# Attention batches of a pre-norm block: where the first scores, the latents and the weighted sums stand in the order of the work

### What does this kernel compute?

```python
# D = 128, H = 16, HD = 64, LD = 32, E = 8
def attn(x):                                   # x already layer-normalized
    q = einsum('bld,dhk->blhk', x, Wq)
    latent = einsum('bld,dc->blc', x, Wkv_down)
    k = einsum('blc,chk->blhk', latent, Wk_up)
    v = einsum('blc,chk->blhk', latent, Wv_up)
    a = einsum('bqhd,bkhd->bhqk', q, k) / sqrt(64)
    a = softmax(where(causal, a, -big), axis=-1)
    y = einsum('bhqk,bkhd->bqhd', a, v)
    return einsum('bqhd,hdo->bqo', y, Wout)

def ffn(x):                                    # x already layer-normalized, 8192 tokens
    logits = x @ gate_w.T + gate_b
    logits = logits * rsqrt(mean(logits**2) + eps) * rms_w
    g = max(softmax(logits / 0.5))
    norm_g = g / (g + 1e-6)
    h = gelu(einsum('nd,edh->neh', x, w1) + b1)
    y = einsum('neh,ehd->ned', h, w2) + b2
    return (y * norm_g).sum(over experts)

x = x + attn(layernorm(x))
x = x + ffn(layernorm(x))
```

### Which lines change?

- The query-major scores of head group 0 of batch i+2 and the key-major scores of head group 0 of batch i+1 are made in the step of batch i, between the denominators of groups 0 to 2 and of group 3. Their maxima and their exponentials move into that step too.
- All `weigh` matmuls of a batch stand together at the end of its step; latents, queries and their rests are spread between the score groups before them. Batch i+3's transposed input is made in the step of batch i, one step earlier, in `banks[1]`.
- The two stacked copies of a query's high part lie on adjacent rows and are written by one transfer per head group; with one more per head group for the low part that makes 8 transfers for 12. The two small transfers of the maxima go from ACT's queue to the sync engine's.
- The low part of the latents is no longer a VectorE subtraction. TensorE adds a product with a selection matrix (`less_high`) to the latents in PSUM and ScalarE copies the result. Latents by token are made from the stacked latents with the selection `both`, two matmuls per batch, in place of two fp32 products with the input.

```diff
                 def stack_q(b, r, u):
 
 
-                    for k, src, done in ((0, q_hi, q_hi_done), (2, q_hi, q_hi_done), (1, q_lo, q_lo_done)):
-                        sp.wait_ge(done, 2 * b + 2)
-                        for t in range(NG):
-                            sp.dma_start(Qs[u][k * C:(k + 1) * C, G * t:G * t + G, :].bitcast(F32),
-                                         src[t * C:(t + 1) * C, :, :].bitcast(F32)).then_inc(q_stacked[u][t], 16)
+                    sp.wait_ge(q_hi_done, 2 * b + 2)
+                    for t in range(NG):
+                        sp.dma_start(Qs[u][0:2 * C, G * t:G * t + G, :].rearrange("p h q -> p (h q)").bitcast(F32),
+                                     q_hi[t * C:(t + 1) * C, :, :].rearrange("c j q -> c (j q)").bitcast(F32).unsqueeze(1).to_broadcast(
+                                         [C, 2, G * L])).then_inc(q_stacked[u][t], 16)
+                def stack_low(b, r, u, some):
+
+                    sp.wait_ge(q_lo_done, 2 * b + 2)
+                    for t in some:
+                        sp.dma_start(Qs[u][2 * C:KS, G * t:G * t + G, :].bitcast(F32),
+                                     q_lo[t * C:(t + 1) * C, :, :].bitcast(F32)).then_inc(q_stacked[u][t], 16)
+
+                def stack_m(b, r, u):
+
...
+                stack_m(0, 0, 0)
 
                 def step(i, r, u, ahead):
                     if later(i, 1):
                         spread_sums(i - 1)
                     if ahead >= 2:
                         stack_q(i + 2, *turn(r, u, 2))
+                        stack_low(i + 2, *turn(r, u, 2), (0,))
+                    if ahead:
+                        stack_m(i + 1, *turn(r, u, 1))
+                    if ahead >= 2:
+                        stack_low(i + 2, *turn(r, u, 2), range(1, NG))
                 batches(sp, step)
                 spread_sums(B - 1)
 
...
                 def step(i, r, u, ahead):
                     if ahead == 1:
                         rsqrt_var(0, 0)
-                    if ahead >= 2:
-                        low_xT(i + 2)
                     mask_probs(i, 0, u)
                     sum_probs(i, 0, u)
                     mask_probs(i, 1, u)
+                    sum_probs(i, 1, u)
                     if later(i, 1):
                         divide(i - 1)
                     mask_probs(i, 2, u)
-                    sum_probs(i, 1, u)
                     sum_probs(i, 2, u)
                     mask_probs(i, 3, u)
+                    if ahead >= 3:
+                        low_xT(i + 3)
...
                 def copy_xT(b):
                     act.wait_ge(xT_ready, b + 1)
-                    act.activation(xT_hi[:, :], banks[0][:, 0:L], ACT.Copy)
-                    act.activation(xnT[:, :], banks[0][:, 0:L], ACT.Copy).then_inc(xT_copied, 1)
+                    act.activation(xT_hi[:, :], banks[1][:, 0:L], ACT.Copy)
+                    act.activation(xnT[:, :], banks[1][:, 0:L], ACT.Copy).then_inc(xT_copied, 1)
+
+                def copy_tokens(u):
+                    return act.activation(Ln[u][:, :, :].rearrange("p s c -> p (s c)"), banks[1][:, L:L + QT * C], ACT.Copy)
 
                 def high_latents(b, u):
                     act.wait_ge(lat_ready, b + 1)
-                    act.activation(Ls[u][0:KS, :], banks[0][0:KS, 0:L], ACT.Copy)
-                    act.activation(Ln[u][:, :, :].rearrange("p s c -> p (s c)"), banks[0][:, L:L + QT * C],
-                                   ACT.Copy).then_inc(lat_hi_done, 1)
-
-                def high_queries(b, before):
+                    ins = act.activation(Ls[u][0:KS, :], banks[1][0:KS, 0:L], ACT.Copy)
...
+                    ins.then_inc(lat_hi_done, 1)
+
+                def low_latents(b, u):
+                    act.wait_ge(lat_rest, b + 1)
+                    act.activation(Ls[u][0:2 * C, :], banks[1][0:2 * C, 0:L], ACT.Copy).then_inc(lat_lo_done, 1)
+
...
+                def high_half(b, k):
+                    act.wait_ge(q_ready, 2 * b + k + 1)
+                    act.activation(columns(q_hi, k), banks[k][:, :], ACT.Copy).then_inc(q_hi_done, 1)
+
+                def low_half(b, k):
+                    act.wait_ge(q_rest, 2 * b + k + 1)
+                    act.activation(columns(q_lo, k), banks[k][:, :], ACT.Copy).then_inc(q_lo_done, 1)
...
                 def step(i, r, u, ahead):
-                    if ahead >= 2:
-                        copy_xT(i + 2)
-                    exps(i, 0, u)
-                    if ahead == 1:
-
-                        act.wait_ge(ffn_in, 32)
-                        act.activation(w1_hi, w1_raw[:, :, :], ACT.Copy).then_inc(w_hi_done, 1)
+                    exps(i, 1, u)
                     if not ahead:
                         high_x(0, 0)
                     if ahead >= 2:
                         high_latents(i + 2, (u + 2) % NBUF)
-                    exps(i, 1, u)
-                    if ahead == 1:
+                        low_latents(i + 2, (u + 2) % NBUF)
+                        stacks_gone(turn(r, u, 1))
+                        high_half(i + 2, 0)
+                    elif ahead:
+                        act.wait_ge(lat_ready, B + 1)
+                        copy_tokens((u + 1) % NBUF).then_inc(lat_hi_done, 1)
+                        act.wait_ge(ffn_in, 32)
+                        act.activation(w1_hi, w1_raw[:, :, :], ACT.Copy).then_inc(w_hi_done, 1)
+                    exps(i, 2, u)
+                    if ahead >= 2:
+                        high_half(i + 2, 1)
+                        low_half(i + 2, 0)
+                        low_half(i + 2, 1)
+                    elif ahead:
                         act.activation(w2_hi, w2_raw[:, :, :], ACT.Copy).then_inc(w_hi_done, 1)
                         act.wait_ge(small_done, 1)
-                    if ahead >= 2:
-                        high_queries(i + 2, turn(r, u, 1))
-                    exps(i, 2, u)
-                    copy_o(i, 0)
-                    copy_o(i, 1)
                     exps(i, 3, u)
+                    if ahead >= 3:
+                        copy_xT(i + 3)
                     if not ahead:
 
...
-                    copy_o(i, 2)
-                    if ahead:
-                        stack_m(i + 1, *turn(r, u, 1))
-                    copy_o(i, 3)
+                    for t in range(NG - 1):
+                        copy_o(i, t)
+                    if ahead:
+                        exps(i + 1, 0, (u + 1) % NBUF)
+                    copy_o(i, NG - 1)
                 batches(act, step)
 
 
                 for u in range(NBUF):
                     ins = dve.memset(Ls[u][KS:P, :].bitcast(F32), -1.0)
                 ins.then_inc(ones_set, 1)
+                dve.memset(less_high[:, :].bitcast(F32), 0.0).then_inc(select_zeroed, 1)
                 def token_stats(piece, load, first, n):
 
                     dve.wait_ge(x_in[load], 16)
...
+                                  ALU.subtract).then_inc(wlat_done, 1)
                 token_stats(0, 0, 0, FIRST)
                 dve.wait_ge(consts, 1)
                 dve.tensor_scalar(neg_ident[:, :], ident[:, :], -1.0, None, ALU.mult).then_inc(neg_ready, 1)
+                dve.wait_ge(select_zeroed, 1)
+                dve.tensor_scalar(twice(less_high)[:, :, 1], ident[:, 0:2 * C:2], -1.0, None, ALU.mult).then_inc(select_ready, 1)
+                dve.tensor_tensor(both[:, :], ident[:, 0:2 * C:2], ident[:, 1:2 * C:2], ALU.add).then_inc(select_ready, 1)
                 dve.wait_ge(rstd_done, 1)
                 normalize(0)
                 normalize(1)
...
                 def step(i, r, u, ahead):
                     if later(i, 1):
                         invert_sums(i - 1)
-                    for t in range(NG):
-                        if ahead:
-                            maxima(i + 1, t)
-                        if t == 0 and not later(i, 1):
-                            for p in range(3):
-                                late_stats(p)
-                        if t == 0 and ahead >= 2:
-                            low_latents(i + 2, (u + 2) % NBUF)
-                        if t == 1 and ahead == 1:
-                            small_weights()
-                        if t == 2 and ahead == 2:
-                            chunk_stats(0, 0)
...
-                    if later(i, 1):
-                        residual(i - 1)
-                    if ahead:
-                        split_max(i + 1, *turn(r, u, 1))
+                    if ahead:
+                        maxima(i + 1, 1)
...
+                    if ahead:
+                        maxima(i + 1, 2)
                     if ahead >= 3:
                         if later(i, NBUF):
                             dve.wait_ge(rstd_done, 5)
                         normalize(i + 3)
...
+                    if ahead:
+                        maxima(i + 1, 3)
+                    else:
+                        low_weights(1)
+                    if later(i, 1):
+                        residual(i - 1)
```

(202 more changed lines are left out.)

130 lines of the change are left out of this document (52 added, 78 removed).

### What does the profiler show before the change?

How to read it: one execution, slowest core, us unless ns; L and a number is a source line. 1 busy time by engine, 2 the same in 40 slices (tenths; PEclk the granted TensorE clock), 3 DMA queues, 4 the chain that set the end, 5 groups by cost and what they waited for, 6 DMA issues and landing times. The chain is left out here.

```text
span 1021.7 us, 25463 instructions
## 1 busy us (share of the span) xinstructions
PE 967.5 (95%) x7886; PEld 785.7 (77%) x7886; DVE 765.4 (75%) x3211; ACT 673.3 (66%) x1053; POOL 522.5 (51%) x483
## 2 busy tenths in 40 slices
PE   5499999999999999999999977999999999999997
PEld 4478788777778787787778755888888888888886
DVE  4688877787878788787778775677777777777775
ACT  3146456565656566565656555688888888888886
POOL 2138757575766667575757646433333333333330
PEclk9579989999999999999999988899999999999999
DMA  9634545444454635454454510000000000000000
GB/s 274 149 76 117 128 106 129 118 118 120 116 130 107 143 105 137 113 122 119 118 121 118 136 44 21 1 11 11 11 10 21 10 10 10 10 10 10 11 11 21
DMA packets 55152, 80.57 MB, mean 79 GB/s; under 512 B 9828, under 2 KB 40580, under 8 KB 55108
## 3 DMA queue, kind: packets, MB, share of 16 engines
q1 hardware_dynamic: 51892, 78.96, 30.7%
q10 hardware_dynamic: 3216, 1.07, 0.4%
HBM read 7.64 MB, written 4.19 MB: 12 GB/s over the span
## 5 line engine op out<-in xcount | busy, mean ns | idle before, releaser
L563 DVE CUSTOM_DVE_ANT_0 scores_q<-scores_q,mask 128x128 f32<-128x128 f32 x1008 | 323.3, 392 | 38.2 <-PE scores_q L868 29.9
L655 DVE TENSOR_TENSOR Qstack<-probs,Qstack 128x512 fp32r<-128x512 f32 x256 | 176.8, 691 | 91.9 <-ACT probs L511 90.5
L963 PE MATMUL bank<-Qstack 128*128 128x512 f32 x768 | 219.1, 394 | 4.6 <-DVE Qstack L655 4.5
L452 ACT ACTIVATE probs<-scores_k 128x1536 f32<-128x1536 f32 x126 | 183.1, 1453 | 59.0 <-PE scores_k L883 58.3
L328 POOL TENSOR_SCALAR_AFFINE_SELECT probs<-probs 128x512 f32<-128x512 f32 x256 | 158.3, 642 | 54.7 <-ACT probs L452 52.1
L963 PEld LDWEIGHTS bank<-Qstack 128*128 128x128 f32 x768 | 144.2, 189 | 38.6 <-issue 6.3
L509 ACT ACTIVATE Qstack<-scores_q,b_col 128x512 fp32r<-128x512 f32 x192 | 132.3, 689 | 45.0 <-PE scores_q L956 30.0
L563 DVE DVE_READ_ACCUMULATOR2_ANT qmax<- 128x1 f32 x1024 | 141.7, 138 | 0.7
L442 ACT ACTIVATE O<-bank 128x256 f32<-128x256 f32 x128 | 45.9, 382 | 130.1 <-PE bank L897 122.3
L511 ACT ACTIVATE probs<-scores_q,b_col 128x512 f32<-128x512 f32 x192 | 130.8, 681 | 0.0
L956 PE MATMUL scores_q<-q_hi,Qstack 128*128 128x512 f32 x384 | 123.9, 404 | 0.0
(11 more groups left out here) (160 smaller groups left out, 1746.3 us busy)
## 6 DMA issues: line engine op xcount, KB each, us to landing
Qstack<-q_hi SPq DMA_DIRECT2D x256, 128.0 KB, 2.3
Qstack<-q_lo SPq DMA_DIRECT2D x128, 128.0 KB, 2.3
rdb<-rden SPq DMA_DIRECT2D x128, 128.0 KB, 2.1
out<-probs SPq DMA_DIRECT2D x16, 256.0 KB, 2.3
w_raw<-in_L_ffn_w SPq DMA_DIRECT2D x1, 1024.0 KB, 10.8
X<-in_L_attn_x_bld SPq DMA_DIRECT2D x1, 768.0 KB, 6.7
probs<-in_L_attn_Wq SPq DMA_DIRECT2D x1, 512.0 KB, 4.2
probs<-in_L_attn_Wout SPq DMA_DIRECT2D x1, 512.0 KB, 8.0
```

What stands on the lines that cost most here:

```text
L452: act.activation(Pr[(NG * u + t) % PR][:, 0:PG], bank[:, :, :].rearrange("p a q -> p (a q)"), ACT.Exp).then_inc(exp_done, 1)
L563: ins = dve.tensor_tensor_reduce(part, part, late, 1.0, MASKED, ALU.add, ALU.max, qmax[:, G * t + j, min(a_, 1):min(a_, 1) + 1])
L655: dve.tensor_tensor(h_lo[k % NH], hid[k % NH], h_hi[k % NH].bitcast(F32), ALU.subtract).then_inc(hlo_done, 1)
L963: ins = pe.matmul(sum_banks[u][:, :], ws[:, k, :], hs[k % NH], start=(k == 0 and m == 0), stop=(k == HC - 1 and m == 2))
```

### How long did it take before?

| | |
|---|---|
| time, median of 3 runs | 1020.43 us (1019.98 to 1021.99) |
| profiled execution: time / span | 1023.46 us / 1021.7 us |
| PE, PE weight load (PEld) busy | 967.5 us (95%), 785.7 us (77%) |
| DVE, ACT, POOL busy | 765.4 us (75%), 673.3 us (66%), 522.5 us (51%) |
| `Qstack<-q_hi` transfers, issue to landing | 256 issues of 128 KB, median 2.3 us |
| `Qstack<-q_lo` transfers, issue to landing | 128 issues of 128 KB, median 2.3 us |
| `rdb<-rden` transfers, issue to landing | 128 issues of 128 KB, median 2.1 us |
| maxima (L563) | 1008, mean 392 ns |
| exponentials (L452) | 126 in the batches, mean 1453 ns |
| inversion of the denominators (L580) | 32, mean 1757 ns |

### What happened to the run time?

The edit cost 8.0% of the run time.

The changed kernel took 1103.12 us (median of 4 runs, 1096.96 to 1104.88) against 1020.2 us: a ratio of 1.080, with a 95% interval of 1.0755 to 1.0844. It is 83 us slower. The ratios in this document leave out the one execution that was in a slower state of the chip (1157.06 us, of scores_back). All of the loss is in the attention half. The inversion of the denominators runs once a batch and marks the batches. In the two profiled executions, which are 79 us apart, the first one starts at 86.03 us (before: 72.30), the last at 707.98 us (before: 627.63), and behind the last one the rest takes 392.7 us (before: 394.1). So 13.7 us are lost ahead of the first batch's denominators, 66.6 us over the 31 batches that follow, and 1.4 us are won back.

What follows compares the result with a forecast made beforehand. In the attention half TensorE and VectorE, neither full, hand work back and forth. Terms of up to 3.4 us a batch, less a new wait of some 2 us, were put at 0.5 us net, 15 us over some 29 batches: 1005 us (988 to 1021).

Steps and rivals of the forecast that it cites:

- Neither is full: Attention half: neither TensorE nor VectorE is full; VectorE is busy 80%, about 14.0 us of each 17.57 us batch.
- VectorE and TensorE hand the work back and forth: Attention half: VectorE waits 3.5 us a batch for TensorE or ScalarE; TensorE waits for maxima and inverted denominators.
- The terms of up to 3.4 us a batch: VectorE's waits of 1.28, 0.83 and 0.92 us and the 0.42 us latent subtraction, to be filled, removed or shrunk.
- of some 2 us: Weighing block at the batch's end: VectorE has about one group of maxima there, so a new 2 us wait.
- about even: TensorE's work: one small product more and two fp32 products in a cheaper form, no net size given.
- The transfer queue: Sync queue: low stacks and maxima in a row, but four issues fewer at about 0.63 us each.
- The way to a slower kernel: Transfers landing before scores amid the sums: 0.8 us more wait a batch, about 1029 us; slower by over 0.2%: 0.16.
- Start stays: The start, like the feed-forward half, was to keep its time; no change in us.

Runs made afterwards that it cites:

- scores_back: The changed kernel with only the query-major scores of head group 0 and their maxima put back to the head of the next step; 1142.82 us.

### Why was the prediction wrong?

The kernel became 83 us slower (1103.12 us against 1020.2); the forecast was 15 us faster. The main cause: the new order puts the landing of transfers and new hand-offs between engines inside the sequence of TensorE, which works in order and had next to no idle time. Per batch its idle time rose from 0.36 to 2.16 us and the batch from 17.60 to 19.88 us; the other 0.48 us is more busy time. The loss has two parts, with the runs that show them:

1. **The paired stack transfers, about 37 us.** One transfer now writes both copies of a query's high part. With each of these 256 KB transfers made as two of 128 KB again, and all else as in the changed kernel, it took 1066.05 us. Leaving the pairs and only issuing the low part of head group 0 behind two of them in place of four gave 1070.37 us. The change halves the issues for the high part but does not get the data there sooner: four pairs take 3.83 us to issue, where eight single transfers took 5.02 us, yet the pairs land in 5.0 us (median) where the single ones took 2.3, and the low part that is queued behind them needs 5.6 us (one batch; 2.3 us before). The scores that now stand in the middle of the sums need that low part. TensorE works in order, so everything behind them waited too, 1.2 us in each batch, and the wait closed a loop through the exponentials to the next batch's copies.

2. **The new order on a TensorE that had no time to give, about 46 us.** This is the 1066.05 us without any wait for a transfer against 1020.2. In the profiled executions, 39.3 us apart, the first denominators come 12.1 us later, the batches after the first take 29.4 us more and the rest 2.3 us less. The forecast took VectorE's waiting, 3.5 us of each 17.6 us batch, for time that could be won. It could not. With the maxima of the kernel before cut to 64 columns, which takes 4 us of a batch off VectorE, a batch still took 17.58 us. Shortening VectorE's part alone did not shorten a batch. TensorE was idle for only 0.36 us of each batch of the kernel before: 391.84 of 400 us busy stood in the profile. As far as busy time can be read so, another order of the same matmuls could win at most that, some 11 us in 31 batches. The new order gave TensorE new hand-offs instead: for the normalized input (0.5 us a batch), for the last maxima (0.3), for ScalarE's copies of the low queries (0.3 where they come last), and for exponentials. Its idle time rose to 1.09 us a batch without the pairs and 2.16 us with them, its busy time to 17.54 and 17.72 us. Of the 46 us, 12.5 came back when only the normalization was moved to where VectorE waits (1053.51 us). The trace of that kernel divides the rest: the first denominators come 11 us later than in the kernel before, and the batches after the first take 20 us more in all. Which single hand-off is behind those 20 us is not settled. Moving the early scores up took TensorE's waits for the normalized input and the last maxima nearly away, other waits came in their place, and the time stayed (1064.4 us).

Point by point:

- **"Neither is full"** was wrong for TensorE: it was busy for 391.84 of 400 us, 98%, in the profile before. **"VectorE and TensorE hand the work back and forth"** was right, and more evenly than it was meant. With half of the projection of the kernel before left out, TensorE's busy time became 0.8 us a batch shorter and the time stayed at 1019.9 us, because the last maxima then came 0.76 us too late. With the maxima over 64 columns a batch stayed the same too. So a gain would need both paths shortened; no run here did that.
- **The terms of up to 3.4 us a batch** were the step that failed: waits of VectorE of 1.28, 0.83 and 0.92 us and a subtraction of 0.42 us were added up as time that a batch could lose. The wait of 1.28 us before the inversion did go, and so did the subtraction with its 0.83 us and the 0.92 us at the fourth group (a wait of 0.7 us at the third came for it). But they were slack of VectorE, not terms of the period. A sum of one engine's waits is no gain while another engine is 98% busy.
- **The new wait "of some 2 us" in the block of weighing** was seen rightly and sized too small: VectorE waits 4.48 us there in the batch at 300 us, and 3.7 us with two transfers for each pair.
- **TensorE's work as "about even"** was too low by 0.48 us a batch (busy 17.24 to 17.72 us, with 187 matmuls a batch in both); as busy time also holds latency, no run says whether that is work.
- **The transfer queue** was booked as a gain of four issues at 0.63 us. The issue time did fall; the landing time, which was not in the sum, rose.
- **The way to a slower kernel** that the forecast named had one of the two mechanisms right: transfers that land late in the middle of the sums. It gave them 0.8 us a batch and 1029 us in all. They measured about 1.2 us a batch at the scores alone, with 37 us in all, and the loss from the order was missing from it.
- **"Start stays"** did not hold: the first inversion came at 86.03 us against 72.30. The scores and key-major scores of the next batches now stand ahead of the first batch's last sums; that this is the reason is not shown by a run of its own. In both kernels TensorE has a granted clock of 0.50 from 30 to 60 us, its level of 1.2 GHz, after waits for loads and copies (5.6 us at once for the query weights before, 8.1 us in the changed kernel); from 60 to 90 us it has 0.78 in the changed kernel and 0.98 before. The clock does not account for the late start: with the early scores moved up and the pairs split it was 1.00 from 30 to 60 us, and the first inversion still came at 83.72 us.

The Trainium skill, "Perfetto Trace Analysis", section "Identifying the Most-Contended Engine", holds that matmul busy time is no good measure of how close a kernel is to its roofline, and says to work on the engine with the highest occupancy first. In place of matmul busy time it names, among others, the busy share of the weight loads. In the profile before that was 79% (316.62 of 400 us), level with VectorE's 80%, and the runs agree with a tie: neither 4 us a batch less on VectorE nor 0.8 us less on TensorE made a batch shorter. The forecast read VectorE's share alone.

### What carries over to other kernels?

Before moving work to fill one engine's waits, take work off that engine in a trial that keeps everything else; if the time does not move, its waits are slack and cannot be won while the other engines' work stays as it is. Do the same for the other engine: here neither trial moved a batch, so two paths were level, and a new order would have to shorten both. A wait that it adds inside the sequence of an in-order engine without idle time can come back in nearly its full length in every batch (1.2 us of wait removed here, and a batch 1.05 us shorter). Fewer and larger transfers are a gain only if what is queued behind them is not needed sooner: count the time to landing of the last one that is waited for, not the issues, and issue first what is needed first.

### What did the runs show of the hardware?

- **A transfer that writes each source row to two adjacent rows** (256 KB) took 5.0 us to land and held up the queue (issues of 0.58, 0.60, 1.05 and 1.47 us in a row); two of 128 KB to alternating rows landed in 2.8 us each, at about 0.6 us per issue. The kernel with the pairs was 37 us slower. The output's transfers, also of 256 KB but each row written once, landed in 2.3 us in the same execution, which speaks against the size alone; but they go to another place and stand in a later, emptier stretch, and no run has a 256 KB stack transfer without doubled rows. The Trainium skill, "DMA: Bandwidth & Descriptors", section "Rules for kernel authors", advises to coalesce many small transfers into one large one, and calls those under 64 KB mostly overhead. These were above that size. At 128 KB against 256 KB, with others queued behind, the measurement goes the other way here.
- **The same VectorE operation took twice as long in another place.** The normalization of 128x128 took 347 ns (median) in the kernel before and 780 ns in the changed order (with the pairs split into single transfers). There the first of a batch's two runs beside GpSimd's multiplication of two SBUF operands and the second beside its masking of probabilities: 911 and 665 ns in the batch at 303 us. Moved behind the split of the maxima, with the early scores moved up too, GpSimd was idle beside 35 of 44 (beside the others for some 20 ns), and all 44 took 345 to 348 ns. With the normalization moved alone the median was 346 ns, but 21 of 44 ran beside a subtraction of GpSimd and took up to 659 ns. The Trainium skill, "SBUF — State Buffer", section "Terms", describes a port pair that VectorE and GpSimd lock against each other for a whole instruction. These durations fit that; no run here took GpSimd's operation away alone.
